# A four-layer program in sixteen slots per batch: layer pieces in new slots, dense V products in head pairs, the inverse root on GpSimd, wide programs one behind the other, flags in one word

## The edit

`layers` spreads the first layers of the second batch evenly over the first iteration, and many pieces of `first_layers` and `last_layer` sit in other slots (ScalarE's copies and VectorE's reads move with them). One transposed half of x3 goes through a psP bank instead of psF. In pooling the exponential of the small diagonal tile comes first, and TensorE starts on it alone. The wide V products of two heads, in different 32-column strips of the array, are issued in turn. VectorE stops at mean and variance; GpSimd does the root, with the shift replaced by a multiplication by -0.5. The flags of the eight batches are the bits of one word, loaded once per engine. The wide programs and the narrow-after-wide program lie one behind the other. The second split of the first batch moves from VectorE to GpSimd, and the second split of the others from slot 13 to 15.

```diff
         self.n = 0
 
 
-def flags(eng, live, n):
-
-    return [eng.value_load(live[0:1, i:i + 1], min_val=0, max_val=1) for i in range(n)]
+def flags(eng, word, n):
+
+    bits = eng.value_load(word[0:1, 0:1], min_val=0, max_val=2 ** n - 1)
+    return [bits & 2 ** i for i in range(n)]
 
 
 def iterations(nc, eng, name, counts, live, body):
 
 
+
     n = len(live)
-    begun, forks = [], []
+    begun = []
+    root = nc.cur_bb
     for b in range(n + 1):
         begun.append([c.n for c in counts])
-        forks.append(nc.cur_bb)
-        eng.br_cmp(live[b] if b == 0 else live[b - 1] if b == n else live[b] + live[b - 1], 1,
-                   f"{name}_narrow{b}", f"{name}_aside{b}", "IS_LT")
-        nc.switch_bb(f"{name}_narrow{b}", parent=forks[b])
+        if b < n:
+            fork = nc.cur_bb
+            eng.br_cmp(live[b], 1, f"{name}_narrow{b}", f"{name}_wide{b}", "IS_LT")
+            nc.switch_bb(f"{name}_narrow{b}", parent=fork)
         body(b, False, False)
         eng.br(f"{name}_next{b}")
-        nc.switch_bb(f"{name}_next{b}", parent=forks[b])
+        nc.switch_bb(f"{name}_next{b}", parent=root)
     begun.append([c.n for c in counts])
     body(n + 1, False, False)
-    last = nc.cur_bb
     eng.br(f"{name}_end")
 
     def aside(b, new, old):
...
         body(b, new, old)
         assert [c.n for c in counts] == begun[b + 1]
 
-    for b in range(n + 1):
-        nc.switch_bb(f"{name}_aside{b}", parent=forks[b])
-        if b in (0, n):
+    for b in range(n):
+        if b > 0:
+            nc.switch_bb(f"{name}_both{b}", parent=root)
             aside(b, True, True)
+            if b + 1 < n:
+                eng.br_cmp(live[b + 1], 1, f"{name}_ended{b}", f"{name}_both{b + 1}", "IS_LT")
+                nc.switch_bb(f"{name}_ended{b}", parent=root)
+            eng.br(f"{name}_last{b + 1}")
+        nc.switch_bb(f"{name}_wide{b}", parent=root)
+        aside(b, True, False)
+        if b + 1 < n:
+            eng.br_cmp(live[b + 1], 1, f"{name}_last{b + 1}", f"{name}_both{b + 1}", "IS_LT")
         else:
-            with eng.If(live[b - 1] < 1):
-                aside(b, True, False)
-            with eng.Else():
-                with eng.If(live[b] < 1):
-                    aside(b, False, True)
-                with eng.Else():
-                    aside(b, True, True)
-        eng.br(f"{name}_next{b}")
-    nc.switch_bb(f"{name}_end", parent=last)
+            eng.br(f"{name}_last{b + 1}")
+        nc.switch_bb(f"{name}_last{b + 1}", parent=root)
+        aside(b + 1, False, True)
+        eng.br(f"{name}_next{b + 1}")
+    nc.switch_bb(f"{name}_end", parent=root)
 
 
 def layers(b, t, n, first, last):
 
 
+
     ahead = LEAD - 16
-    if b + 1 < n:
-        if b == 0 and t < ahead:
-            first(1, 2 * t)
-            first(1, 2 * t + 0.5)
-        else:
-            first(b + 1, t + ahead)
+    if b == 0:
+        for i in range(2 * LEAD):
+            if i * 31 // (2 * LEAD) == 2 * t:
+                first(1, i / 2)
+    elif b + 1 < n:
+        first(b + 1, t + ahead)
     if b + 2 < n and t >= 16 - ahead:
         first(b + 2, t + ahead - 16)
...
                             load_f(b - 1)
                     if t == 13 and b + 3 < B:
                         load_xt(b + 3)
-                    if t == 14 and p1:
+                    if t == 15 and p1:
+                        load_stack(b + 1, 1)
                         store_stacks(b + 1, 1, 0)
                         store_stacks(b + 1, 1, 1)
                         store_stacks(b + 1, 1, 2)
-                    if t == 15 and p1:
-                        load_stack(b + 1, 1)
 
             load_p(0)
...
                         mm = pe.matmul(dst[:, i:i + 1], h1[:, i * P:(i + 1) * P], v_sb[:], start=True, stop=True)
                     mm.then_inc(s_colf, 1)
                 if t == 11:
-                    pe.wait_ge(s_exp1, (b + 1) * (T + 2))
+                    pe.wait_ge(s_exp1, b * (T + 2) + 1)
                     dst = bank(0)
                     for i in range(T):
                         pe.matmul(dst[:, D:D + T], ones[:], e_diag[:, i, :], start=(i == 0), stop=(i == T - 1))
                     for i in range(T):
                         mm = pe.matmul(dst[0:T, 0:D], e_diag[:, i, :], x1[:, i, :], start=(i == 0), stop=(i == T - 1))
                     mm.then_inc(s_u, 1)
+                if t == 11.5:
+                    pe.wait_ge(s_exp1, (b + 1) * (T + 2))
                     dst = bank(1)
                     for i in range(T):
                         mm = pe.transpose(dst[:, i * P:(i + 1) * P], pin[:, i, :], ident[:])
...
                     pe.wait_ge(s_x2, (b + 1) * T)
                     for c in range(C):
                         turned(x2, bank(1 - c), c, s_x2T)
-                if t in (15, 15.5, 16.5, 17.5):
-                    o, side = int(t > 16), int(t in (15.5, 17.5))
-                    if t == 15:
+                if t in (14.5, 15, 19, 19.5):
+                    o, side = int(t > 16), int(t in (15, 19.5))
+                    if t == 14.5:
                         pe.wait_ge(s_x2Tc, (b + 1) * C)
                     w_sb = (wq_sb, wk_sb)[side]
                     dst = bank(1 - side)
                     for c in range(C):
                         mm = pe.matmul(dst[:], w_sb[:, c, o * P:(o + 1) * P], xT[:, c, :], start=(c == 0), stop=(c == C - 1))
                     mm.then_inc(s_qk, 1)
-                if t in (19, 19.5):
-                    k = int(t > 19)
+                if t in (20, 21):
+                    k = int(t > 20)
                     dst = bank(1 - k)
                     for i in range(2):
                         j = 2 * k + i
...
                 pe.matmul(psT[k % 2][:], Ks[:, h, k * P:(k + 1) * P], Qs[:, h, :], start=True, stop=True)\
                     .then_inc(s_st, 1 if wide else 2)
 
-            def output(b, h, k):
+            def output_pair(b, h, k):
 
                 if k == 0:
-                    pe.wait_ge(s_wmul, b * H + h + 1)
+                    pe.wait_ge(s_wmul, b * H + h + 2)
                 if h % 4 == 0 and k == 0:
                     pe.wait_ge(s_vc, 2 * b + 2)
                     after(pe, s_oc, b * G + h // 4)
-                r = HP * (h % 4)
-                mm = pe.matmul(psO[r:r + DH + 1, :], V[:, b % 2, k, h, :], prob_at(h, k, True), start=(k == 0), stop=(k == T - 1))
-                if k == T - 1:
-                    mm.then_inc(s_pv, 1)
+                for i in (h, h + 1):
+                    r = HP * (i % 4)
+                    mm = pe.matmul(psO[r:r + DH + 1, :], V[:, b % 2, k, i, :], prob_at(i, k, True),
+                                   start=(k == 0), stop=(k == T - 1))
+                    if k == T - 1:
+                        mm.then_inc(s_pv, 1)
 
             def output_group(b, g):
 
...
                     if t == 10.5:
                         pe.wait_ge(s_o, (b + 1) * G)
                     turned(o_sb, fbank(), int(t > 10.5), s_fT)
-                if t in (12.5, 14):
-                    k = int(t > 12.5)
+                if t in (11.5, 14.5):
+                    k = int(t > 11.5)
                     if k == 0:
                         pe.wait_ge(s_fTc, 2 * C * b + C)
                     dst = fbank()
...
                             mm = pe.matmul(dst[:, i * D:(i + 1) * D], fT[:, c, j * P:(j + 1) * P], wo_sb[:, c, :],
                                            start=(c == 0), stop=(c == C - 1))
                     mm.then_inc(s_x3p, 1)
-                if t in (16, 16.5):
-                    if t == 16:
-                        pe.wait_ge(s_x3, 2 * b + 2)
-                    turned(x3, fbank(), int(t > 16), s_fT)
+                if t == 16:
+                    pe.wait_ge(s_x3, 2 * b + 2)
+                    turned(x3, fbank(), 0, s_fT)
+                    turned(x3, bank(0), 1, s_fT)
                 if t == 19:
                     pe.wait_ge(s_fTc, 2 * C * (b + 1))
                     pe.wait_ge(s_loadf, (b + 1) * LOADF * 16)
...
                     for c in range(C):
                         mm = pe.matmul(dst[0:A3, :], lw1_sb[:, c, :], fT[:, c, :], start=(c == 0), stop=(c == C - 1))
                     mm.then_inc(s_h3, 1)
-                if t in (22, 23):
-                    k = int(t > 22)
+                if t in (22.5, 23.5):
+                    k = int(t > 22.5)
                     if k == 0:
                         pe.wait_ge(s_h3c, b + 1)
...
                             if t < LAG_T and is_f and (old or k < TN):
                                 scores_t(b - 1, t - LAG_T + H, k, old)
                         else:
-                            if t >= LAG_V and is_a and new:
-                                output(b, t - LAG_V, k)
-                            if t < LAG_V and is_f and old:
-                                output(b - 1, t - LAG_V + H, k)
+                            h = t - LAG_V
+                            if h >= 0 and h % 2 and is_a and new:
```

(95 more changed lines are left out.)

## The computation

```python
# x: (8, 512, 256) f32; every layer adds its result to x
def layer0(x, id):            # adapter of the batch's profile, and layer norm
    z = relu(x @ down_w[id] + down_b[id])
    y = x + z @ up_w[id] + up_b[id]
    return (y - mean(y)) * rsqrt(var(y) + EPS) * g[id] + b[id]
def layer1(x, type):          # pooling over a prefix, a postfix, or all but oneself
    s = tanh(x @ W1 + b1) @ v
    p = softmax(where(mask(type), s[:, None, :], -1e30))
    return (p @ x) / count
def layer2(x, prior_mask, idx, ok, u):      # 16 heads of 16; sparse or dense by batch
    lam = 10 * exp(-5 * u); use_sparse = lam >= 1
    dense = softmax(Q K^T / 4 + lam * where(prior_mask, 0, -1)) @ V
    sparse = softmax over 32 listed keys of each row (indices below 256) @ V[listed]
    return where(use_sparse, sparse, dense) @ Wo.T + bo
def layer3(x, lang):          # adapter of the batch's language, and layer norm
    h = relu(x @ W1[lang] + b1[lang])
    y = x + h @ W2[lang] + b2[lang]
    return (y - mean(y)) * rsqrt(var(y) + EPS) * gamma[lang] + beta[lang]
x = x + layer0(x); x = x + layer1(x); x = x + layer2(x); x = x + layer3(x)
```

## The kernel as it stood

| what | before |
|---|---|
| median of 3 runs | 973.45 us (964.1 to 980.89) |
| profiled execution, its own time | 964.62 us |
| its span, from first to last instruction | 962.8 us |
| mean granted clock of TensorE | 0.829 |
| busy: TensorE, VectorE, ScalarE, GpSimd | 715.9, 711.1, 320.9, 268.9 us |
| chain that ended last: TensorE, VectorE, issue, ScalarE | 45%, 32%, 12%, 6% |
| VectorE's idle time before its mask reductions with nothing seen to release it | 20.2 us in 3 pieces, the longest 11.9 us, ending at 625.3 us |
| scores of the wide batch reduced | 476.7 to 612.6 us |

### Profiler output for the unedited kernel

How to read it: one execution, slowest core, us unless ns; L and a number is a source line. 1 busy time by engine, 2 the same in 40 slices (tenths; PEclk the granted TensorE clock), 3 DMA queues, 4 the chain that set the end, 5 groups by cost and what they waited for, 6 DMA issues and landing times.

```text
span 962.8 us, 11742 instructions
## 1 busy us (share of the span) xinstructions
PE 715.9 (74%) x2950; PEld 337.0 (35%) x2950; DVE 711.1 (74%) x2087; ACT 320.9 (33%) x651; POOL 268.9 (28%) x268
## 2 busy tenths in 40 slices
PE   3477469778867876887588798599987787885773
PEld 1233224334434443443333223223344343522331
DVE  8987555797698689778786986376587959868663
ACT  0113114433534343434133343144342534432320
POOL 3310032502642343326023224023052205311100
PEclk9569656967987899789797799899997989777777
DMA  5205310631443253325231133120234123421011
GB/s 170 49 23 184 100 50 23 202 101 50 137 128 83 77 156 104 83 78 180 80 84 34 44 114 111 41 84 1 77 108 131 35 78 121 146 58 40 2 46 39
DMA packets 72970, 83.12 MB, mean 86 GB/s; under 512 B 12700, under 2 KB 64676, under 8 KB 72868
## 3 DMA queue, kind: packets, MB, share of 16 engines
q1 hardware_dynamic: 68260, 80.91, 28.3%
q10 hardware_dynamic: 4608, 1.08, 0.5%
HBM read 48.01 MB, written 33.55 MB: 85 GB/s over the span
## 4 chain that ended last, share of the span: by engine, by line
PE 45%; DVE 32%; issue 12%; ACT 6%; POOL 2%; ACTq 2%; DVEq 1%; POOLq 0%
DVE psS L1031 6%; DVE prob L1044 5%; PE psO L624 5%; PE psT L613 4%; PE psS L603 4%; PE psO L637 3%; PE psP L582 3%; PE psP L549 3%; PE psP L590 2%; DVE mx L1031 2%; PE psP L569 2%; PE psP L568 2%; PE psF L697 2%; DVE stats L1003 2%; PE psF L688 2%
## 5 line engine op out<-in xcount | busy, mean ns | idle before, releaser
L1031 DVE CUSTOM_DVE_ANT_0 psS<-psS,unlisted 128x256 f32<-128x256 f32 x448 | 176.7, 454 | 95.6 <-PE psS L603 61.8
L790 ACT ACTIVATE prob<-psT 128x512 f32<-128x512 f32 x288 | 158.0, 596 | 159.6 <-PE psT L613 146.7
L603 PE MATMUL psS<-Ks,Qs 96*128 96x256 bf16 (+1 forms) x512 | 109.8, 319 | 112.9 <-DVE mx L1031 91.4
L1044 DVE SCALAR_TENSOR_TENSOR prob<-prob,count_t 128x1024 f32<-128x1024 f32 x112 | 158.0, 1411 | 10.4 <-ACT prob L790 10.3
L1380 POOL CAST nm_parts<-nm 16x128 bf16<-16x128 f32 x32 | 14.8, 463 | 522.8 <-ACT nm L893 522.8
L603 PEld LDWEIGHTS psS<-Ks,Qs 96*128 96x128 bf16 x512 | 45.6, 103 | 192.1 <-DVE mx L1031 117.9
L613 PE MATMUL psT<-Qs,Ks 99*128 99x512 bf16 x288 | 100.3, 424 | 5.7 <-ACT prob L790 5.4
L1031 DVE DVE_READ_ACCUMULATOR2_ANT mx<- 128x1 f32 x512 | 71.3, 139 | 0.0
L624 PE MATMUL psO<-prob,V 128*17 128x512 f32 x128 | 64.0, 608 | 1.7 <-ACT oT_sb L804 1.7
L637 PE MATMUL psO<-prob,V 128*17 128x512 f32 x448 | 63.6, 693 | 0.1
L1031 DVE CUSTOM_DVE_ANT_0 psS<-psS,mask_a 128x512 f32<-128x512 f32 x64 | 43.2, 712 | 18.6 <-PE psS L603 15.7
(11 more groups left out here) (203 smaller groups left out, 1203.7 us busy)
## 6 DMA issues: line engine op xcount, KB each, us to landing
stacks<-parts SPq DMA_DIRECT2D x32, 384.0 KB, 3.5
Qs<-stacks SPq DMA_DIRECT2D x32, 384.0 KB, 4.2
Ks<-stacks SPq DMA_DIRECT2D x32, 384.0 KB, 5.2
stacks<-parts SPq DMA_DIRECT2D x32, 256.0 KB, 2.5
xin<-in_xt SPq DMA_DIRECT2D x8, 512.0 KB, 5.3
x_spill<-x SPq DMA_DIRECT2D x8, 512.0 KB, 3.2
stacks<-parts SPq DMA_DIRECT2D x32, 128.0 KB, 1.8
x<-x_spill SPq DMA_DIRECT2D x8, 512.0 KB, 4.0
```

The lines of the kernel that those rows point to most:

```text
L603: pe.matmul(scores_at(t, wide), Qs[0:KR, h, t * P:(t + 1) * P], Ks[0:KR, h, 0:n], start=True, stop=True)\
L790: act.activation(prob_at(h, k, wide), psT[k % 2][:], ACT.Exp).then_inc(s_exp, each)
L1031: dve.tensor_tensor_reduce(s, s, mask[:, t, 0:n], 1.0, NEG, ALU.add, ALU.max, mx[:, (h // 4) % 2, h % 4, t:t + 1]).then_inc(s_max, 1)
L1044: dve.scalar_tensor_tensor(out=p, in0=p, scalar=-NEG, in1=by, op0=ALU.min, op1=ALU.mult).then_inc(s_wmul, 1)
```

## Measured

The kernel now needs 4.2% less time.

The changed kernel takes 928.93 us (median of 4 runs, 926.34 to 940.12) against 975.72 us (4 runs, 964.1 to 980.89): a ratio of 0.9581, 95% interval 0.945 to 0.9711. The profiled execution took 926.34 us, its span is 924.3 us (962.8 before), the granted clock 0.822 (0.829).

What follows compares the result with a forecast made beforehand. VectorE and TensorE together were taken to hold the narrow batches, TensorE to lead in the wide one; savings 25 + 19 + 9 + 4 + 5 = 62 us, from 973 to about 911, called 914 us, between 886 and 948 8 times in 10.

Steps and rivals of the forecast that it cites:

- root: Inverse root moved from VectorE to GpSimd: about 45 us off VectorE, a bit more than half counted, 25 us saved.
- head pairs: Wide V products on TensorE, two heads overlapping: about 30 us of TensorE saved, 18 to 20 us reaching the end.
- wide programs in a row: VectorE's first mask reductions stand 20.2 us, 11.9 of it at the jump after the wide batch's program; 9 us back.
- one flag load: One flag load in place of eight: 4 us saved.
- new slots: New places of the pieces shorten the pooling hand-offs: 5 us saved, held with little sureness.
- GpSimd does it in slack: GpSimd does the inverse root in 1.5 slots of slack, about 9 us, while it is idle.
- reaches the end: Of about 30 us TensorE saves on wide V products, 18 to 20 shorten the kernel, mostly where VectorE is half idle.
- the 77 us after the wide batch: Stretch read as led by TensorE, busy 65.0 of 77 us while VectorE does only 40.7.
- Programs and flags: Wide programs one behind the other and one flag load in place of eight: together 13 us saved.
- The way it could have turned out slower: GpSimd's 14-instruction chain comes late and VectorE waits: 4 us for each of 16 chains, 64 us back, about 976 us.

## Review

### Why the forecast held in its total and not in all its parts

The forecast was 914 us, between 886 and 948, made of five savings: root 25, head pairs 19, wide programs in a row 9, one flag load 4, new slots 5. Measured were 928.9 us, a ratio of 0.9581, about 41 us by the ratio and 47 by the medians where 62 were summed. Two of the terms, the head pairs and the new slots, failed, and the root's came out by another path.

**Main cause.** The gain is the root's move to GpSimd together with the wide programs behind one another and the flag word. These alone, with every piece in its old slot and without pairs, give 0.9624 of the 0.9581, that is 37 of 41 us. The root alone gave 0.9862 (13 us), programs and flag word alone 0.985 (15 us); the 9 us between their sum and 37 lie inside the intervals (about 6 us each) and are not explained. The granted clock may have a part in them: it was 0.837 to 0.851 in the four runs with both, and 0.821 to 0.843 and 0.821 to 0.830 with either alone.

**The root, 25 us: half of it alone.** Adding the move alone to the old kernel saved 13 us. The forecast took 45 us off VectorE, counted 25 of them because TensorE stands close behind, and put no new cost against them. Of the 45, 37.8 us were busy time, and VectorE's busy time fell by only 30 us, because the last layer's second applies (passes over 128x256 tiles with two operands in SBUF) took 8 us more while a split ran. A split is a group of three large GpSimd instructions on queries and keys. VectorE also waited 13.2 us for GpSimd's root. In the whole change it waited 14.1 us, in four waits of at most 4.1 us, so "GpSimd does it in slack" held nearly, but not for nothing.

In the changed kernel, putting the root back on VectorE costs 22 to 24 us (952.8 us). That this is near the forecast's 25 is luck: there the Newton steps would run beside a split and take 56.7 us instead of 25.3, a price that the forecast did not have. And VectorE did not get less busy by the whole change, with 711.1 us before and 712.4 after. The forecast overlooked that GpSimd's large instructions and VectorE's with two SBUF operands delay each other. The changed kernel puts a split of 6.6 us beside four applies that take 1.67 us without it, and they take 6.24 us; the three groups of applies grew by 45.4 us (13.4, 24.0, 15.3 to 37.2, 31.4, 29.5). The Trainium skill, "SBUF — State Buffer", section "Who interferes with whom", says that a VectorE instruction with two SBUF inputs contends with a GpSimd instruction that reads SBUF. The trace agrees: the applies have two inputs in SBUF, while the mask reductions, which find the row maxima and have one input in PSUM, stayed at 455 ns.

**The new slots, 5 us: wrong.** Alone they made the kernel 1.1% slower (989.3 us): the second split, moved from slot 13 to 15, ran beside the Newton steps, which went from 25.3 to 58.3 us. Nor did waits get shorter on the whole there: VectorE was idle 248.9 us where it had been 251.7, for what the pooling sums gave (28.9 to 8.0 us) came back as waits for the last layer and the output projection. Beside the other parts the slots gave nothing that can be seen (0.9585 without them, 0.9581 with them): VectorE's idle time was 29 us less, and its busy time 30 us more, because with the root on GpSimd the split meets the applies instead. That these collisions cost time is shown: with both splits held back until the applies were through, and nothing else changed, VectorE was busy 46.4 us less and the kernel took 907.6 us, 0.9278 (0.9201 to 0.9355), about 30 us less by the ratios and 21 by the medians.

**The head pairs, 18 to 20 us: wrong step.** The overlap came as forecast, with TensorE's time on the wide V products at 64.0 us before and 32.6 after. The step that failed is the share that "reaches the end". Alone the pairs gave 0.9989 (0.9942 to 1.0035), and on top of root and programs 0.4 points, 4 us by the ratios and 9 by the medians, within the intervals. The forecast read the 77 us after the wide batch as TensorE's, and that reading stands: some 12 of them went by in the stand between two programs (a time without work and with nothing visible to wait for), and in the 64.7 us behind it TensorE was busy 61.9. What it put at nothing is what TensorE does with the freed time. With the pairs alone the clock granted to it in that stretch was 0.83 instead of 0.98, and its other instructions there took 36.9 us instead of 30.2, which gave back half of the 12.9 us saved on the V products; the other half went into waits for VectorE. Over the whole kernel the clock was 0.799 to 0.817 in ten runs, and 0.813 to 0.836 in thirteen of the kernel before on the same chip, and TensorE's busy time fell by 10.8 us and not by 30. How much of the missing gain is the clock's and how much the hand-off of scores was not run apart. On top of root and programs the clock of the wide batch and the next stayed (0.85 and 0.95, then 0.86 and 0.92), and in the profiles these two were 6 and 8 us shorter.

**Programs and flags, 13 us: right.** Alone they gave 15 us. Between the two wide programs VectorE's stand of 11.9 us and TensorE's of 10.0 us went, and the wide batch was 6.5 us shorter; VectorE's stand of 4.8 us at the flag loads went too, and the first iteration began 5.9 us sooner. No run changed the flags alone.

So the total came within 15 us of the forecast: of the some 20 us that the sum of 62 lacks, 15 are the pairs' and 5 the new slots', while the 9 us more that root and programs brought together made up for most of what the root lacked. The way it could have turned out slower, VectorE waiting for GpSimd's chain, was priced at 64 us and came to 14.1 us of waits; what was missing among the risks was the collision, at 21 to 30 us.

### What to carry to other kernels

- Before work moves to GpSimd, or a GpSimd piece moves to another slot, look at which VectorE instructions run there. Here, beside instructions with two SBUF operands, it gave back all the VectorE time that the move had won; beside reductions from PSUM it cost nothing (457 ns against 455). Compare the mean ns of every VectorE group before and after: a group at twice its mean with the same shape may be a collision, and its timeline beside GpSimd's tells. Holding GpSimd back by one wait for each split was worth 3% here.
- A slot plan tuned for waits alone can raise busy time. Here it cut VectorE's idle time by 29 us, added 30 us of busy time and brought nothing.
- Time taken off TensorE can come back as a lower granted clock and as waits for another engine. Look at the clock and at the busy time of its other instructions in the same stretch: here 30 us were taken off one group, 11 us off the engine, and nothing off the kernel.

### What the runs showed of the hardware

- The delay between a GpSimd split and VectorE reaches the smallest instructions: Newton steps of 128x4 went from 191, 173 and 162 ns on average to 512, 313 and 390 ns when the split moved beside them, and it works both ways, as a GpSimd step of 0.20 us took 1.05 us while VectorE multiplied a 128x1024 tile of exponentials with its counts.
- Between two programs that did not lie one behind the other, with three comparisons on the way, VectorE stood 11.9 and TensorE 10.0 us without work or any visible releaser; with the programs in a row and one comparison both stands were gone. A jump into the first of them left VectorE 3.3 to 3.7 us without work in either layout.
- Eight flag loads one after the other left VectorE 4.8 us without visible work; with one load this was gone.
- TensorE's granted clock fell where its work was thinned out: from 650 to 690 us it was 1.00, the 2.4 GHz level, with TensorE busy 38.1 of 40 us, and 0.83 with the pairs alone, TensorE busy 35.0 of 40 us.
- The V products of two heads, matmuls on f32 with 17 columns of weights each, placed in different 32-column strips and issued in turn, took 32.6 us in all instead of 64.0. The Trainium skill, "TensorE: Matmul & The Clock Gate", part 3 on packing small matmuls, says that small matmuls at different tile positions run concurrently; the trace agrees, with a mean of 614 ns each as before (608).
